# One exponential of 2048 columns for each attention unit, a step ahead, in place of two of 1024

### What is the reference?

```python
q = (ht @ Wq + bq).reshape(T, H, HD) / jnp.sqrt(jnp.float32(HD))
k = (hs @ Wk + bk).reshape(S, H, HD)
v = (hs @ Wv + bv).reshape(S, H, HD)
logits = jnp.einsum('thd,shd->hts', q, k)
logits = jnp.where(edge_mask[None] != 0, logits, NEG)
probs = jax.nn.softmax(logits, axis=-1)
ctx = jnp.einsum('hts,shd->thd', probs, v).reshape(T, D)
attn = ctx @ Wo + bo
```

### What was edited?

ScalarE exponentiates a whole unit of 2048 columns with one operation, whose accumulator gives the whole row's sum at once, so that VectorE's addition of two half sums goes. The operation for unit n + 1 stands in step n, at the place where the second half of unit n stood, between the copies of chunk 2 of unit n - 1 and of chunk 0 of unit n. Unit 0 is done ahead of its step. TensorE waits once for each unit.

```diff
             def turn_probs(u, pair):
                 if real(u):
                     for c in (2 * pair, 2 * pair + 1):
-                        if c % 2 == 0:
-                            pe.wait_ge(C_probs, u * 2 + c // 2 + 1)
+                        if c == 0:
+                            pe.wait_ge(C_probs, u + 1)
                         wait_slot(pe, u, c)
...
-            def exponentiate(u, half):
+            def exponentiate(u):
                 if real(u):
-                    if half == 0:
-                        act.wait_ge(C_least, place(u // QUAD * QUAD + QUAD - 1, u % QUAD))
-                    here = ring[:, u % (2 * QUAD), half * HALF:(half + 1) * HALF]
+                    act.wait_ge(C_least, place(u // QUAD * QUAD + QUAD - 1, u % QUAD))
+                    here = ring[:, u % (2 * QUAD), :]
                     act.activation(here, here, ACT.Exp, bias=least[:, u % (2 * QUAD), QUAD - 1:QUAD], scale=-1.0,
-                                   accum_out=sums[:, u, half:half + 1]).then_inc(C_probs, 1)
+                                   accum_out=sum_all[:, u // HEADS, u % HEADS:u % HEADS + 1]).then_inc(C_probs, 1)
...
             for n in C_STEPS:
-                exponentiate(n, 0)
+                if n == C_STEPS[0]:
+                    exponentiate(n)
                 if real(n - 2):
                     act.wait_ge(C_av, (n - 1) * CH)
                     after(act, C_turned, n - 3)
                     act.copy(contextT[:, (n - 2) % 2, :], pa[:, (n - 2) % 2, 0:P]).then_inc(C_contextT, 1)
                 copy_even(n - 1, 2)
-                exponentiate(n, 1)
+                exponentiate(n + 1)
                 if real(n - 2):
                     act.wait_ge(C_turned, n - 1)
                     act.copy(unscaled[:, (n - 2) // HEADS, (n - 2) % HEADS, :], pa[:, (n - 2) % 2, P:P + HD]).then_inc(C_unscaled, 1)
                 copy_even(n, 0)
...
             def finish_context(t):
...
-                both = sums[:, t * HEADS:(t + 1) * HEADS, :]
                 dve.wait_ge(C_unscaled, HEADS * (t + 1))
-                dve.tensor_tensor(sum_all[:, t, :].rearrange("p (h o) -> p h o", o=1), both[:, :, 0:1], both[:, :, 1:2], ALU.add).then_inc(C_recip, 1)
-                dve.wait_ge(C_recip, 2 * t + 1)
                 dve.reciprocal(recip[:, t, :], sum_all[:, t, :]).then_inc(C_recip, 1)
-                dve.wait_ge(C_recip, 2 * t + 2)
+                dve.wait_ge(C_recip, t + 1)
```

More of the change, by code:

```diff
@@ L131, in build @@
         halves, quarters = sb("halves", [P, 2 * HD]), sb("quarters", [P, HD])
-        sums, sum_all = sb("sums", [P, UNITS, 2]), sb("sum_all", [P, TT, HEADS])
+        sum_all = sb("sum_all", [P, TT, HEADS])
         past_early = sb("past_early", [P, PAST_EARLY])
```

### What did one profiled run look like?

The page is one execution under the profiler, slowest core; times in us unless marked ns, Lnnn a source line. Parts: engine busy times, 40 slices in busy tenths (PEclk is TensorE's granted clock), DMA queues, the critical chain, the costliest instruction groups (busy, mean ns, idle before and its releaser), DMA issues.

```text
span 313.7 us, 6483 instructions; the slowest of 8 cores (309.2 to 313.7 us)
## 1 busy us (share of the span) xinstructions
PE 282.7 (90%) x2472; PEld 244.9 (78%) x2472; DVE 256.7 (82%) x561; ACT 199.8 (64%) x322; POOL 80.4 (26%) x90
## 2 busy tenths in 40 slices
PE   0599957989999999999999999988999999999696
PEld 0489747988999999999999999755566656677486
DVE  1886799999999999999999767776888888953771
ACT  1145667877778977777977773115669878697160
POOL 5224999700000000000000000040099800000300
PEclk9999987999999999999999999987999999999999
DMA  6979523798234432334000000000700000000000
GB/s 152 246 141 209 149 113 134 203 262 264 89 145 150 153 134 84 104 135 153 18 14 5 2 0 3 0 0 8 261 2 3 2 1 2 2 3 2 0 2 33
DMA packets 14162, 26.52 MB, mean 85 GB/s; under 512 B 3762, under 2 KB 11826, under 8 KB 12082
## 3 DMA queue, kind: packets, MB, share of 16 engines
q1 hardware_dynamic: 14132, 26.11, 28.4%
HBM read 25.85 MB, written 0.26 MB: 83 GB/s over the span
## 4 chain that ended last, share of the span: by engine, by line
PE 77%; DVE 12%; issue 5%; ACT 2%; DMA 2%; POOL 1%; DVEq 0%; ACTq 0%; POOLq 0%
PE pa L528 27%; PE pt L444 11%; PE pq L444 8%; PE pq L616 6%; PE pq L464 5%; PE pa L631 5%; PE pt L563 4%; PE pt L574 4%; DVE edge L937 3%; PE pt L728 2%; DMA x_in_rows<-in_x 2%; PE pa L737 2%; DVE edge_mask L923 1%; PE pa L597 1%; PE pa L473 1%
## 5 line engine op out<-in xcount | busy, mean ns | idle before, releaser
L528 PE MATMUL pa<-proj_a,weight_a 128*128 128x256 f32 x256 | 75.6, 295 | 4.5 <-issue 3.6
L528 PE MATMUL pa<-proj_a,weight_b 128*128 128x256 f32 x256 | 73.1, 285 | 0.0
L528 PE MATMUL pa<-proj_b,weight_a 128*128 128x256 f32 x256 | 73.0, 285 | 0.0
L528 PEld LDWEIGHTS pa<-proj_a,weight_a 128*128 128x128 f32 x256 | 49.5, 193 | 7.6 <-issue 7.6
L528 PEld LDWEIGHTS pa<-proj_b,weight_a 128*128 128x128 f32 x256 | 49.7, 194 | 0.0
L528 PEld LDWEIGHTS pa<-proj_a,weight_b 128*128 128x128 f32 x256 | 49.6, 194 | 0.0
L791 ACT CAST weight_a<-pq 128x1024 fp32r<-128x1024 f32 x32 | 32.6, 1018 | 23.3 <-PE pq L444 22.5
L852 ACT ACTIVATE ring<-ring,least 128x1024 f32<-128x1024 f32 x32 | 37.1, 1158 | 8.2 <-DVE least L1031 8.2
L402 POOL TENSOR_TENSOR brstd<-own_var,minus_half 128x1 f32<-128x1 f32 x16 | 8.8, 552 | 129.6 <-DVE own_var L974 129.6
L946 DVE TENSOR_TENSOR weight_b<-pq,weight_a 128x1024 fp32r<-128x1024 f32 x32 | 39.1, 1222 | 3.0 <-ACT weight_a L791 3.0
L1031 DVE CUSTOM_DVE_ANT_0 ring<-pq,mask,least 128x512 f32<-128x512 f32 x48 | 34.0, 747 | 7.4 <-PE pq L616 7.4
(11 more groups left out here) (164 smaller groups left out, 526.9 us busy)
## 6 DMA issues: line engine op xcount, KB each, us to landing
adj_in<-in_adj SPq DMA_DIRECT2D x16, 1024.0 KB, 6.4
x_in_rows<-in_x SPq DMA_DIRECT2D x4, 512.0 KB, 8.4
x_tile<-in_x SPq DMA_DIRECT2D x16, 128.0 KB, 3.3
w<-in_L_gnn_W SPq DMA_DIRECT2D x2, 1024.0 KB, 8.1
w<-in_L_gnn_W SPq DMA_DIRECT2D x1, 256.0 KB, 5.0
att<-in_L_gnn_attn SPq DMA_DIRECT2D x2, 128.0 KB, 6.1
target_rows<-in_L_gnn_h_target SPq DMA_DIRECT2D x1, 256.0 KB, 8.7
wk<-in_L_gnn_Wk SPq DMA_DIRECT2D x1, 256.0 KB, 3.7
```

What stands on the lines that cost most here:

```text
L528: last = pe.matmul(pa[:, t % 2, 0:D], weights[:, h, k * P:(k + 1) * P], rows[:, j, :], start=(j == 0 and i == 0), stop=(j == NT - 1 and i ...
```

### What were the times without the change?

| | before |
|---|---|
| median time, us | 316.16 |
| profiled execution, its own time, us | 315.5 |
| its span in the profile, us | 313.7 |
| spans of the eight cores, us | 309.2 to 313.7 |
| TensorE matmul busy, us | 282.7 (90%) |
| VectorE busy, us | 256.7 (82%) |
| ScalarE busy, us | 199.8 (64%) |
| chain that ended last: TensorE, VectorE, ScalarE | 77%, 12%, 2% |

### Did it help?

The kernel now needs 4.9% more time.

The change made the kernel slower: 331.3 us (median of 11 runs) against 315.7 us (median of 10), a ratio of 1.0489, 95% interval 1.0466 to 1.0512. That is 15.6 us more. A few disturbed runs are left out of the ratio.

The account below looks back on a forecast made before the run. TensorE was taken to set the pace in the twelve steps with score rounds, ScalarE after unit 12. The terms 5.8 + 3.3 + 1.0 - 0.4 + 0.4 added 10.1 us, for a forecast of 326.3 us, range 319 to 333.

Parts of the forecast that it names:

- ScalarE's saving is off the path: Twelve attention steps with score rounds: TensorE works nearly without a gap; one exponential takes 2.02 us against 2 x 1.16 us.
- The turn starts 3.3 us late: Boundaries at units 4, 8, 12: chunk 0's copy waits behind the exponential, adding about 2.9, 2.9 and 3.3 us.
- a ring: After unit 12: turn, copy, exponential, context copy, copy take some 4.2 us against 3.75; two such steps add about 1.0.
- The last step and the removed addition: End of the attention loop: a last step free of an exponential and VectorE's dropped addition give back 0.2 us each.
- The start adds 0.4 us: Start of the attention loop: unit 1's exponential precedes a copy, which adds 0.4 us.
- the way towards 335 us: Slower outcome outside the sum: three 3 us idle stretches could lower TensorE's granted clock for some microseconds each.

### Why was the prediction right, and which term it lacked?

The measured cause of the 15.6 us: in steps 3, 7 and 11 ScalarE's program has the exponential of the next group's first unit, which must wait for scores that this very step makes, ahead of the copy of the current unit's chunk 0, which is ready long before and which TensorE needs next. TensorE stands idle for 2.94 us each time, and at 13 of the 24 such waits (three on each of eight cores) its granted clock fell to half for some microseconds. With that copy moved ahead of the exponential in these steps alone (and in step 15, where there is no next unit) the kernel fell from 331.3 to 319.9 us; with the old half operations in the new order it stayed at 331.2 us. The large part is the order, not the width of the operation.

The prediction said 326.3 us, range 319 to 333, slower by over 2% with a chance of 0.79. Direction and range held; the middle was 5 us too low. The range held by its width: with the waits alone (filled, so that the clock held) the kernel took 324.1 us and with the fallen clock 331.3 us, and both lie in it. Step by step, with the starts of TensorE's turns of the second halves, on core 0 of the kernel before and core 0 of the changed kernel with its three idle stretches filled by five products of no other use each ("idle filled"), both at full clock throughout the loop (a step at full clock repeats from core to core within about 0.15 us), and on the slowest core (core 1) of the changed kernel:

| from the turn of unit to that of | before, us | idle filled, us | changed, slowest core, us |
|---|---|---|---|
| 2 to 3 | 4.65 | 7.50 | 7.51 |
| 3 to 7 | 18.60 | 21.16 | 22.73 |
| 7 to 11 | 18.63 | 21.16 | 23.95 |
| 11 to 12 | 4.04 | 3.88 | 6.17 |
| 12 to 14 | 7.14 | 7.78 | 7.79 |
| 2 to 14 | 53.06 | 61.48 | 68.15 |

- ScalarE's saving is off the path: right. The exponentials' busy time fell by 5.0 us (37.1 to 32.1) while the kernel lost 15.6.
- The turn starts 3.3 us late, which adds 2.9 us net at each of the first two boundaries and 3.3 at the third: right in mechanism, too high in size. TensorE's wait was 2.94 us; the first turn came 2.85 us late (7.50 - 4.65), and from one boundary to the next the cost was 2.5 us (21.16 - 18.6), at the third too. The forecast had 9.1 us for the three; the table gives 2.85 + 2.56 + 2.53 = 7.9 us.
- In the last steps the new order makes a ring (a circle of turn, copy, exponential and copies, each waiting for the one before) of some 4.2 us where a step took 3.75, and two such steps add 1.0: too high. The ring is there, but at 3.89 us a step. The 3.75 us before held for one step only, from unit 12 to 13 (3.72 us); the next two took 3.42 us each. The step from 11 to 12 got 0.2 us shorter, so from unit 11 to unit 14 the cost was 0.5 us (11.66 - 11.18).
- The last step and the removed addition give back 0.2 us each: half right. The step from unit 14 to 15 took 3.42 us before and after, so nothing came of the first. From the turn of unit 15 to the first turn of the feed-forward part's input it was 10.26 us before and 10.09 with the stalls filled: 0.2 us for the addition, as forecast.
- The start adds 0.4 us: wrong, next to none of it came. From the turn of unit 0's first half to that of its second it took 3.35 us before and 3.44 after on the two slowest cores; in both TensorE waited 1.2 us for the minimum ahead of round 4 in between.
- The rows of waiting thus add up to 8.2 us (7.9 + 0.5 - 0.2), where the forecast had 10.1; the times gave 8.5 us (324.06 - 315.52), 1.6 us less than the forecast. The closeness of 8.2 and 8.5 is in part chance: the parts ahead of the loop and behind it differ from core to core. From the first turn of the feed-forward part's input to the end seven cores of the kernel before took 16.9 us and one 19.4; with the stalls filled seven took about 18.1 and one 16.9, the longer ones at a lower granted clock. With one profiled execution of each, whether the change has a part in that is not shown.
- The term that failed: the granted clock had no term in the sum. The prediction named it only as the way towards 335 us, "three idle stretches of 3 us could lower TensorE's granted clock". It belonged in the sum: five added products in each stretch, which change no order and leave the wait as long, took the kernel from 331.3 to 324.1 us, and on the slowest core 6.7 of its 15.1 us from unit 2 to unit 14 are the difference between the last two columns.

Too much waiting (+1.6) and no clock (-7.2) make the 5 us that the middle was off, less the half microsecond by which the forecast started higher (316.2 against 315.7 us).

Two things spoke for such a term. The kernel before had shown, ahead of the loop, that the clock can fall behind waits: on its slowest core TensorE was busy for 0.6 of each microsecond from 204 to 206 us, the granted clock was at 0.50 from 209 us, and it came back between 215 and 216. And the metric is the slowest of eight cores. In the changed kernel's profiled execution the clock fell at 13 of the 24 waits at its boundaries. From the turn of unit 2 to that of unit 14 core 2, with one fall, took 63.2 us, and the slowest core, with three, 68.2 us; at full clock the same stretch takes 61.5 us. On the slowest core the first fall cost 1.6 us (22.73 - 21.16 in the table), the two others 2.8 and 2.3 us. A cost that only some cores catch each time is counted nearly in full. The rest of the 10.2 us between the ends of these two cores (330.0 and 319.8 us) lies 4.0 us ahead of that part and 1.2 us behind it.

What the single operation costs without the new order was measured too: at the head of its own step it made 319.5 us, 4.0 us over before. TensorE waits 0.9 us at each boundary for a copy behind it, and in the last steps it is 4.03 us a step, where the halves had 3.42 to 3.72. That TensorE could begin behind the first half is the likely reason; its wait for the whole unit was not tried apart from the single operation. So neither part of the change pays in this kernel: TensorE sets the pace through most of the loop, and only the removed addition gave 0.2 us.

Left open: why the same idle stretch of 2.9 us lowers the clock on some cores and not on others in one execution. Core 1's fell at all three boundaries, core 2's at the second alone, core 4's at the third alone.

### What carries over to other kernels?

When an operation that waits for late data is moved forward in an in-order engine's program, look at what stands behind it: a short copy with ready inputs inherits the whole wait, and its reader on the critical engine inherits it too. Check the steps where the wait is longest (here three of sixteen, at the group boundaries), not the steady step. If such a stall leaves TensorE idle for about 3 us or more, as here, price the matmuls behind it at the lower clock as well, on the slowest core; if the stall can't be removed, filler products in it can be worth their place (here 7.2 us).

### What did the runs show of the hardware?

Filler work of 2.44 us in each stall kept the clock at full level from 236 to 296 us on all eight cores, though it left 0.57 us of idle time at each boundary. The waits of 0.9 us at the boundaries, in the kernel with the copy put first and in that with the single operation in its own step, didn't lower the clock on any core, nor did the waits of 0.4 us in the last steps. Of the 24 waits of 2.91 to 2.95 us in the changed kernel (three boundaries, eight cores) 13 were followed or ended by a fall of the clock, of the 24 of 3.28 to 3.31 us with both half operations in the new order 18. On the slowest core the clock fell 1.5 us behind the end of the first idle stretch, but within the second. A stretch of lower clock made the eight transposes take 1.95 instead of 1.07 us and the sixteen small matmuls on the values 1.08 instead of 0.64 us.

Behind the loop too the clock differed from core to core, before the change as after it: from the first turn of the feed-forward part's input to the end a core took 16.9, about 18.1 or 19.3 us.
